# Order of loads and of VectorE's splits in the setup of a fused cross-attention and mixture-of-experts kernel

**Profile.** How to read it: one execution, slowest core, us unless ns; L and a number is a source line. 1 busy time by engine, 2 the same in 40 slices (tenths; PEclk the granted TensorE clock), 3 DMA queues, 4 the chain that set the end, 5 groups by cost and what they waited for, 6 DMA issues and landing times.

```text
span 1361.0 us, 27015 instructions
## 1 busy us (share of the span) xinstructions
PE 1252.1 (92%) x7540; PEld 961.7 (71%) x7541; DVE 960.1 (71%) x2149; ACT 893.8 (66%) x1874; POOL 373.4 (27%) x580
## 2 busy tenths in 40 slices
PE   5928999999888899999999999999996999999997
PEld 4927888888666567767777677777774666787775
DVE  5517888888678888888888888888885673433332
ACT  3303444444348789999999999999995783334332
POOL 0002222222200011310213102130005174667775
PEclk9878999999899999999999999999999898999999
DMA  5055777777665247455674555744559677887874
GB/s 185 14 171 176 277 259 252 267 261 254 237 171 137 60 135 171 86 126 140 159 170 85 125 138 153 179 83 127 134 122 251 243 188 185 242 190 131 143 139 59
DMA packets 114301, 225.28 MB, mean 166 GB/s; under 512 B 27627, under 2 KB 35963, under 8 KB 111941
## 3 DMA queue, kind: packets, MB, share of 16 engines
q1 hardware_dynamic: 86517, 181.76, 44.4%
q0 software_dynamic: 26624, 42.04, 17.2%
q10 hardware_dynamic: 1104, 0.81, 0.2%
HBM read 89.72 MB, written 77.75 MB: 123 GB/s over the span
## 4 chain that ended last, share of the span: by engine, by line
PE 72%; DVE 7%; DMA 7%; ACT 5%; issue 4%; SPq 3%; another core or an unknown queue 1%; POOL 1%; POOLq 1%; DVEq 0%; ACTq 0%
PE banks L237 14%; PE banks L239 13%; PE banks L238 13%; PE banks L1241 8%; PE banks L1222 8%; PE banks L1200 7%; DMA out_dram<-plain,score_bias 4%; ACT plain L928 2%; ACT banks L921 2%; DVE plain L1761 2%; SPq L417 2%; PE banks L1330 1%; PE banks L1070 1%; PE banks L1108 1%
## 5 line engine op out<-in xcount | busy, mean ns | idle before, releaser
L237 PE MATMUL banks<-parts 128*128 128x512 f32 (+8 forms) x1036 | 418.4, 404 | 29.7 <-DVE parts L1542 7.4
L239 PE MATMUL banks<-parts 128*128 128x512 f32 (+8 forms) x1036 | 398.4, 385 | 0.0
L238 PE MATMUL banks<-parts 128*128 128x512 f32 (+8 forms) x1036 | 397.9, 384 | 0.0
L1761 DVE TENSOR_REDUCE plain<-banks 128x1 f32<-128x512 f32 x512 | 339.9, 687 | 72.8 <-PE banks L1200 54.8
L921 ACT ACTIVATE banks<-banks,plain 128x512 f32<-128x512 f32 x512 | 345.1, 679 | 15.5 <-DVE plain L1761 15.2
L928 ACT ACTIVATE plain<-banks 128x1024 f32<-128x1024 f32 x256 | 265.8, 1038 | 45.7 <-PE banks L1222 40.4
L237 PEld LDWEIGHTS banks<-parts 128*128 128x128 f32 (+2 forms) x1036 | 198.9, 192 | 79.0 <-issue 18.3
L239 PEld LDWEIGHTS banks<-parts 128*128 128x128 f32 (+2 forms) x1036 | 197.6, 191 | 39.1
L238 PEld LDWEIGHTS banks<-parts 128*128 128x128 f32 (+2 forms) x1036 | 199.0, 192 | 28.6
L1200 PE MATMUL banks<-parts 96*128 96x512 f32 x512 | 181.2, 405 | 0.2 <-issue 0.2
L1222 PE MATMUL banks<-parts 104*128 104x512 f32 x512 | 176.0, 425 | 2.6 <-ACT plain L928 2.6
(11 more groups left out here) (193 smaller groups left out, 1532.0 us busy)
## 6 DMA issues: line engine op xcount, KB each, us to landing
parts<-parts SPq DMA_DIRECT2D x385, 128.0 KB, 2.4
parts<-h_turned SPq DMA_DIRECT2D x46, 512.0 KB, 6.2
experts_split<-parts SPq DMA_DIRECT2D x32, 512.0 KB, 4.1
h_turned<-parts SPq DMA_DIRECT2D x32, 512.0 KB, 2.9
parts<-experts_split SPq DMA_DIRECT2D x8, 2048.0 KB, 9.1
plain<-in_x_dram SPq DMA_DIRECT2D x32, 256.0 KB, 4.1
plain<-in_L_ffn_W_experts_dram SPq DMA_DIRECT2D x32, 256.0 KB, 4.2
out_dram<-plain SPq DMA_DIRECT2D x32, 256.0 KB, 2.8
```

The lines of the kernel that those rows point to most:

```text
L237: pe.matmul(out, stat[0], mov[0], start=first, stop=False)
L238: pe.matmul(out, stat[0], mov[1], start=False, stop=False)
L239: return pe.matmul(out, stat[1], mov[0], start=False, stop=last)
L1761: dve.tensor_reduce(nmx[:, k, t:t + 1], bank[SB[t]][:], AX.X, ALU.max, negate=True).then_inc(q["f_max"], 1)
```

**Starting point.**

| what | value |
|---|---|
| median of three runs | 1365.55 us (1362.95 to 1366.89) |
| the profiled execution's own time | 1362.68 us |
| its span in the trace | 1361.0 us |
| TensorE busy in the span | 1252.1 us (92%) |
| VectorE, ScalarE busy | 960.1 us (71%), 893.8 us (66%) |
| TensorE busy from 60 to 80 us | 17.95 of 20 us |
| TensorE busy from 80 to 100 us | 0.00 of 20 us |
| TensorE busy from 120 to 140 us | 19.96 of 20 us |

**Computes.**

```python
def xattn(h, ext):            # h = layernorm(x), ext = ctx
    q = h @ Wq + bq
    k_tok, v_tok = h @ Wk + bk, h @ Wv + bv
    k_ext, v_ext = ext @ Wk + bk, ext @ Wv + bv
    scores = concat([einsum('bsh,bsh->bs', q, k_tok)[..., None],
                     einsum('bsh,beh->bse', q, k_ext)], -1)
    probs = softmax(scores)
    return probs[..., :1] * v_tok + einsum('bse,beh->bsh', probs[..., 1:], v_ext)

def ffn(h):                   # h = layernorm(x)
    q, k, v = split_heads(h @ W_qkv + b_qkv, 16)
    attn_out = softmax(q @ k.T / sqrt(32)) @ v
    combine = top2_of(softmax(h @ W_gate + b_gate))
    return attn_out + einsum('bsef,bse->bsf', einsum('bsd,edf->bsef', h, W_experts) + b_experts, combine)

x = x + xattn(layernorm(x), ctx)
x = x + ffn(layernorm(x))
```

**Patch.**

- The rows of bq and bk are loaded on SyncE's queue, behind the weights Wq and Wk, instead of ScalarE's; the other small loads stay on ScalarE's queue and now share one semaphore. ScalarE starts with a small activation of its own.
- The expert chunks 0 and 1 are loaded once the bias rows are used up, and w_qkv (3 MB) once the staged weights are, both ahead of the twelve stores of `vext`; they stood behind them.
- VectorE makes the low parts of N as soon as each high part is there. The dot products with the bias rows, the low parts of Wv, of the column c1 and of the gate weights move between and behind them, in part into the loop over G. ScalarE's order follows. TensorE waits for the last of these ahead of the projected rows.

```diff
--- before.py
+++ after.py
@@ -402,12 +402,21 @@
 
             setup_weights(wq, 0, "in_wq")
             setup_weights(wk, 1, "in_wk")
+            sp.dma_start(raw[0], bq.rearrange("(a n) -> a n", a=1).broadcast_to([P, D])).then_inc(q["in_bias"], 16)
+            sp.dma_start(raw[1], bk.rearrange("(a n) -> a n", a=1).broadcast_to([P, D])).then_inc(q["in_bias"], 16)
             sp.dma_start(est[0:E, :, :], ctx.rearrange("b e d -> e b d")).then_inc(q["in_ctx"], 16)
             setup_weights(wv, 2, "in_wv")
             for t in range(T):
                 sp.dma_start(xin[:, t, :], x_t[t]).then_inc(q[f"x_in{t}"], 16)
 
-
+            def load_chunk(e, c):
+                sp.dma_start(raw[c % 2], w_exp[bass.ds(e, 1), c * P:(c + 1) * P, :].rearrange("e p n -> p (e n)")).then_inc(q[f"ws_in{c % 2}"], 16)
+
+            sp.wait_ge(q["w_ready"], 2 * C + 1)
+            load_chunk(0, 0)
+            load_chunk(0, 1)
+            sp.wait_ge(q["w_ready"], 2 * C + 3)
+            sp.dma_start(wraw, w_qkv.rearrange("(c p) n -> p c n", p=P)).then_inc(q["in_wqkv"], 16)
             for i in range(VE_TILES):
                 sp.wait_ge(q["set_free"], n_ve + i + 1)
                 at_row, end = ve_cols(i)
@@ -416,8 +425,6 @@
                     n = min(W - w, end - at_row)
                     sp.dma_start(full(vext_rows[w:w + n, :, b, :]), full(staged[i][at_row - VE_ROWS * i:at_row - VE_ROWS * i + n])).then_inc(q["in_vext"], 16)
                     at_row += n
-            sp.wait_ge(q["set_free"], n_end)
-            sp.dma_start(wraw, w_qkv.rearrange("(c p) n -> p c n", p=P)).then_inc(q["in_wqkv"], 16)
             sp.dma_start(bqk[:], b_qkv.rearrange("(c p) -> p c", p=P)[:, 0:2 * C], allow_slow_non_contiguous=True).then_inc(q["in_fb"], 16)
             sp.dma_start(bvf[:], b_qkv.rearrange("(a n) -> a n", a=3)[2:3, :].broadcast_to([P, D])).then_inc(q["in_fb"], 16)
 
@@ -429,9 +436,6 @@
             def fetch_turned(b):
                 for t in range(T):
                     sp.dma_start(fT_in[:, t], ft_dram[b * T + t]).then_inc(q[f"f_in{t}"], 16)
-
-            def load_chunk(e, c):
-                sp.dma_start(raw[c % 2], w_exp[bass.ds(e, 1), c * P:(c + 1) * P, :].rearrange("e p n -> p (e n)")).then_inc(q[f"ws_in{c % 2}"], 16)
 
             def store_chunk(e, c):
                 sp.wait_ge(q["ws_lo"], e * C + c + 1)
@@ -461,8 +465,6 @@
                         turned_out(b * T + t - 1, t + T - 1)
 
             sp.dma_start(be_dram, b_exp.rearrange("(a e) n -> a (e n)", a=1)).then_inc(q["in_wv"], 16)
-            load_chunk(0, 0)
-            load_chunk(0, 1)
             tiles(0, True, True)
             with sp.Fori(1, B - 1) as b:
                 tiles(b, True)
@@ -760,11 +762,11 @@
 
         @block.scalar
         def _(act):
+            act.wait_ge(q["made_consts"], 3)
+            act.activation(fence[:, 7:8], cst[:, 0:1], ACT.Identity)
             act.wait_ge(q["in_wq"], 16)
-            act.dma_start(raw[0], bq.rearrange("(a n) -> a n", a=1).broadcast_to([P, D])).then_inc(q["in_bias"], 16)
-            act.dma_start(raw[1], bk.rearrange("(a n) -> a n", a=1).broadcast_to([P, D])).then_inc(q["in_bias"], 16)
-            act.dma_start(gws[:], w_gate.rearrange("(c p) n -> p c n", p=P)).then_inc(q["in_bias"], 16)
-            act.dma_start(bv_all[:], bv.rearrange("(a n) -> a n", a=1).broadcast_to([P, D])).then_inc(q["in_bias"], 16)
+            act.dma_start(gws[:], w_gate.rearrange("(c p) n -> p c n", p=P)).then_inc(q["in_bg"], 16)
+            act.dma_start(bv_all[:], bv.rearrange("(a n) -> a n", a=1).broadcast_to([P, D])).then_inc(q["in_bg"], 16)
             act.dma_start(bg_all[:], b_gate.rearrange("(a n) -> a n", a=1).broadcast_to([P, NE])).then_inc(q["in_bg"], 16)
 
             def hi(n, out, src, bias=0.0):
@@ -776,24 +778,23 @@
             for m in range(C):
                 hi(n_wkT + m, wkT[0][:, m, :], bank[C + m][:])
             hi(n_N, N[0][:, N_ORDER[0], :], bank[N_ORDER[0]][:])
-            act.wait_ge(q["in_bias"], 64)
-            act.copy(gw[:, :, 0], gws[:]).then_inc(q["w_hi"], 1)
+            hi(n_N + 1, N[0][:, N_ORDER[1], :], bank[N_ORDER[1]][:])
             act.wait_ge(q["in_wv"], 16)
             for c in range(2):
                 act.copy(wvp[0][:, c], wst[2][:, c]).then_inc(q["w_hi"], 1)
-            hi(n_N + 1, N[0][:, N_ORDER[1], :], bank[N_ORDER[1]][:])
+            hi(n_N + 2, N[0][:, N_ORDER[2], :], bank[N_ORDER[2]][:])
             for c in range(2, C):
                 act.copy(wvp[0][:, c], wst[2][:, c]).then_inc(q["w_hi"], 1)
-            act.wait_ge(q["made_ones"], 3)
-            for c in range(C):
-                act.wait_ge(q["w_ready"], c + 1)
-                act.activation(c1rep[0][:, c, :], ones[:], ACT.Identity, scale=c1[:, c:c + 1]).then_inc(q["w_hi"], 1)
-            for i in (2, 3):
-                hi(n_N + i, N[0][:, N_ORDER[i], :], bank[N_ORDER[i]][:])
+            hi(n_N + 3, N[0][:, N_ORDER[3], :], bank[N_ORDER[3]][:])
             for b in range(B):
                 hi(n_eT + b, eT[0][:, :, b * W:b * W + E], bank[C + b % C][:, 0:C * W].rearrange("p (c w) -> p c w", c=C)[:, :, 0:E])
             for i, m in enumerate(N_ORDER[1:]):
                 hi(n_A + i, A[0][:, m, m * P:D], bank[m][:, m * P:D])
+            act.wait_ge(q["w_ready"], C)
+            for c in range(C):
+                act.activation(c1rep[0][:, c, :], ones[:], ACT.Identity, scale=c1[:, c:c + 1]).then_inc(q["w_hi"], 1)
+            act.wait_ge(q["in_bg"], 48)
+            act.copy(gw[:, :, 0], gws[:]).then_inc(q["w_hi"], 1)
             for k in range(2 * C):
                 m, f = k // 2, k % 2
                 act.wait_ge(q["set_staged"], 2 * k + 3)
@@ -1169,7 +1170,7 @@
                         for item in BEFORE[2 * t:2 * t + 2]:
                             opening(item)
 
-            pe.wait_ge(q["w_ready"], 3 * C + 3)
+            pe.wait_ge(q["w_ready"], 4 * C)
             for i in range(VE_TILES):
                 ve(i)
                 if i == 3:
@@ -1384,32 +1385,26 @@
                 m = N_ORDER[i]
                 lo(n_N + i, N[1][:, m, :], bank[m][:], N[0][:, m, :]).then_inc(q["set_free"], 1)
 
-            dve.wait_ge(q["in_bias"], 64)
-            for c in range(C):
-                row_dots(c1, wst[1][:, c, :], raw[0], c, c)
             n_lo(0)
-            for c in range(C):
+            dve.wait_ge(q["in_bias"], 32)
+            for i in range(1, 3):
+                for c in (2 * i - 2, 2 * i - 1):
+                    row_dots(c1, wst[1][:, c, :], raw[0], c, c)
+                n_lo(i)
+            for c in range(2):
                 row_dots(c2, wst[0][:, c, :], raw[1], c, C + c)
-            row_dots(bq_bk, raw[0], raw[1], 0, 2 * C)
-            n_lo(1)
-            dve.wait_ge(q["w_hi"], 1 + C)
-            dve.tensor_tensor(wvp[1], wst[2], full(wvp[0]), ALU.subtract).then_inc(q["w_ready"], 1)
-            dve.tensor_tensor(gw[:, :, 1], gws[:], full(gw[:, :, 0]), ALU.subtract).then_inc(q["w_ready"], 1)
-            dve.wait_ge(q["w_hi"], 1 + 2 * C)
-            for c in range(C):
-                dve.scalar_tensor_tensor(out=c1rep[1][:, c, :], in0=ones[:], scalar=c1[:, c:c + 1], in1=full(c1rep[0][:, c, :]),
-                                         op0=ALU.mult, op1=ALU.subtract).then_inc(q["w_ready"], 1)
-            n_lo(2)
             n_lo(3)
-            dve.wait_ge(q["set_free"], n_N + 1)
             dve.tensor_copy(A_pair[:, :, C - 1, (C - 1) * P:D], full(N_pair[:, :, C - 1, (C - 1) * P:D])).then_inc(q["set_staged"], 1)
-            dve.wait_ge(q["w_ready"], 3 * C + 3)
             for b in range(B):
                 cols = slice(b * W, b * W + E)
                 lo(n_eT + b, eT[1][:, :, cols], bank[C + b % C][:, 0:C * W].rearrange("p (c w) -> p c w", c=C)[:, :, 0:E],
                    eT[0][:, :, cols]).then_inc(q["set_free"], 1)
             for i, m in enumerate(N_ORDER[1:]):
                 lo(n_A + i, A[1][:, m, m * P:D], bank[m][:, m * P:D], A[0][:, m, m * P:D]).then_inc(q["set_free"], 1)
+            for c in range(2, C):
+                row_dots(c2, wst[0][:, c, :], raw[1], c, C + c)
+            dve.wait_ge(q["w_ready"], 2 * C)
+            dve.tensor_tensor_reduce(x1[:, 1, :], raw[0], raw[1], 1.0, 0.0, ALU.mult, ALU.add, bq_bk[:]).then_inc(q["w_ready"], 1)
             def g_lo(k):
 
                 m, f = k // 2, k % 2
@@ -1426,8 +1421,18 @@
                                   ALU.add).then_inc(q["set_staged"], 1)
                 dve.wait_ge(q["set_staged"], 2 * k + 2)
                 dve.tensor_scalar(staging[:, :, E:W], staging[:, :, E:W], c1[:, m:m + 1], None, ALU.add).then_inc(q["set_staged"], 1)
+                if k in (1, 3):
+                    dve.wait_ge(q["w_hi"], k + 1)
+                    dve.tensor_tensor(wvp[1][:, k - 1:k + 1], wst[2][:, k - 1:k + 1], full(wvp[0][:, k - 1:k + 1]), ALU.subtract).then_inc(q["w_ready"], 1)
+                if k in (5, 6):
+                    dve.wait_ge(q["w_hi"], 2 * C)
```

(7 more changed lines are left out.)

**Predicted.** The setup-to-tile seam was taken as bound by SyncE's queue. Stores from near 54 us, 24 us long plus a few us of delay, land at 79 to 87 us; of 25 to 33 us gained, 27 gives 1338.5 us, range 1330 to 1347.

**Effect.**

| | before | after |
|---|---|---|
| median | 1364.25 us (1358.44 to 1366.89) | 1341.42 us (1337.45 to 1344.97) |
| profiled execution: own time, span | 1362.68 us, 1361.0 us | 1344.97 us, 1343.3 us |

The forecast of 1338.5 us was 2.9 us too low, inside its range.

A forecast was written before the change was run, and what follows sets the result against it.

The forecast's parts named there:

- The main cause: Between setup and tiles: ScalarE's 32.0 us wait for the first chunk, loaded last on SyncE's queue, ends with early loads.
- The next gate: Behind the first chunk: the next chunk copy and first product with projected rows wait for the last store's landing.
- how long the stores take: SyncE's twelve stores of projected rows: 24 us, the last landing at 79 to 87 us.
- a collision of the early weights with the stores: Under the first stores: part of the weights' 20.1 us transfer may lie there, a few us of delay.
- A smaller term: the setup: Setup: TensorE's 6.8 us wait mostly returned, about 1.5 us lost to gate weights; stores start about 5 us earlier.
- A fear that did not come true: Early weights beside the first stores: a few us of delay; at the strongest, stores take twice 24 us, about 1370 us.
- The end: Behind the first product: TensorE is full, so the gain, taken as 27 us, stays until the end.

**Why the prediction held, and which of its terms did not.**

**The main cause, as forecast.** Between the setup and the tiles, ScalarE's first copy of an expert chunk stood 32.0 us, and with it the exponential behind it in ScalarE's order, because the chunk's load was last in SyncE's in-order queue, behind 23.9 us of stores of projected context rows and 11.8 us of a bias row that itself stood behind 3 MB of weights. With the loads ahead of the stores that wait is gone and the first product with the projected rows starts at 91.0 instead of 111.9 us. Moving the loads alone, without VectorE's new order, gave 19.8 of the 21.5 us by which the tile stage ends earlier, and a ratio of 0.989 against 0.984 for the whole, which their intervals do not tell apart. VectorE's order without the early loads had the wait back (30.8 us) and a ratio of 0.9985, not told apart from 1.

**The next gate, as forecast.** Behind the chunk the last store's landing holds the second chunk's copy and the first product; the trace shows both waiting for it, 13.1 and 10.7 us.

**The term that was mis-sized: how long the stores take.** The forecast took the 24 us in which SyncE issues the twelve stores for their whole duration, and let the last one land at 79 to 87 us. The issue did take 23.9 us, but the last landing came 34.2 us after the first issue, at 91.0 us. The queue's row tells when the issuing ends, not when the data is there. So the first product gained 20.9 us, not the 25 to 33 that were forecast. That the time still came out near the forecast is in part luck: from a start at 54 us and 24 us of stores, a gain of 27 us leaves about 7 us for a collision of the early weights with the stores, which did not occur, and this allowance covered most of the 10.3 us that the last landing came behind the end of the issue.

**Why the stores are slow.** From 60 to 64 us, while pieces of 47 and 31 rows were on the way, 0.07 of the DMA engines' time was busy, 1/16 being 0.0625, at 19 GB/s. At that rate these two pieces, 312 KB, would take 16.8 us by themselves, an estimate from that row. In the same kernel, with a piece of 78 rows on the way from 58.5 to 60 us, the share was 0.73 at 203 GB/s. The kernel before has the same slow stretch, 3.2 us behind its first store and without any early load, so it could have been read in its trace (the last three numbers are TensorE's granted clock, the share of the DMA engines that was busy, and GB/s):

```profile
62.00:66.00 4.00, 4.00 (x21) 3.21 (x20) 2.08 (x3) 0.81 (x2) 0.00 (x0) 1.00 0.07 19
```

With the same bytes cut at multiples of 16 rows, the rest of each piece by itself, the stretch from 60 to 64 us moved 126 GB/s at a share of 0.59, TensorE's wait for the stores was gone, and the kernel took 0.973 of the time before, 1.2 points under the change itself. So the way the stores were cut made them slow; that run had 21 pieces instead of 12, and sizes and number were not changed apart. The Trainium skill, "DMA: Bandwidth & Descriptors", section "Why a DMA increments its semaphore by 16 and not by 1", says that a transfer is spread over the largest number of engines, at most 16, that divides its slowest dimension on both sides. The share of 0.07 agrees with it, as 47 and 31 have no divisor from 2 to 16; the other shares do not test it as closely.

**A smaller term: the setup.** The forecast had the stores start 5 us earlier, near 54 us, after 1.5 us lost to a new wait for the gate weights' low part. That wait was 2.2 us, and in the profiled execution the stores began at 56.8 us, only 2.0 us earlier. In two runs of the same VectorE order with the weights loaded late they began at 54.0 and 53.8 us, as forecast. The 2.8 us against the first of them lie in two places. About 1.3 us were lost ahead of the wait, which TensorE reached at 47.9 us instead of 46.6 and 46.4; there its granted clock was 0.50 until 36 us, and until 34 us in the two runs. About 1.5 us were lost behind the wait, where the clock fell, so that the first tile of projected rows ran partly at 1.2 GHz and the first store came 6.7 us behind that tile's first product instead of 5.2. The changed kernel's stretch (the first number behind the comma is TensorE's busy time):

```profile
48.00:50.00 2.00, 0.00 (x0) 0.00 (x0) 1.86 (x6) 0.63 (x2) 0.00 (x0) 1.00 1.00 402
50.00:52.00 2.00, 1.90 (x5) 1.54 (x6) 1.37 (x5) 0.05 (x1) 0.47 (x3) 0.60 1.01 424
52.00:54.00 2.00, 2.00 (x6) 1.53 (x6) 0.00 (x0) 0.00 (x0) 0.60 (x2) 0.55 0.32 132
```

The same wait, 2.2 us in each, was followed by a fall in the run with the other cuts, whose weights are early too (first row), and by none in the two runs with late weights (the second row is one of them):

```profile
50.00:52.00 2.00, 2.00 (x6) 1.50 (x6) 0.85 (x3) 0.00 (x0) 0.88 (x4) 0.50 0.97 406
```

```profile
50.00:52.00 2.00, 2.00 (x11) 1.58 (x10) 0.26 (x3) 0.00 (x0) 1.08 (x4) 1.00 0.00 0
```

In both executions in which it fell, the 3 MB of weights were on the way during the wait. Two executions against two do not show whether they have a part in it or whether it is chance. In what was lost while the clock was at 0.50 until 36 us they have none: they were issued at 43.3 us.

**A fear that did not come true.** The forecast allowed for the early 3 MB of weights lying under the first stores. They landed at 54.5 us, ahead of the first store, and the stores took 34.2 us, as against 34.0 with only the loads moved, where the weights went out at 30.2 us. With the weights loaded late instead, the stores took 36.5 us to the last landing, the third chunk went out at 95.2 instead of 88.6 us, and the tile stage ended 2.6 us later: their early place gains a little.

**The end.** The 20.9 us at the first product became 21.5 us at the end of the tile stage and 22.8 us in the medians (17.7 us in the two profiled spans, whose self-attention differed by 2.6 us). That TensorE would be full behind the first product and keep the gain was right: it was busy 20.00 of the 20 us from 120 to 140 us. A shorter gain at the first product than forecast (20.9 for 27 us) is what set the time above the forecast. The gain was 4.2 us short of it, and the time only 2.9 us above, as the kernel before took 1.3 us less when the two were timed together (1364.25 for 1365.55 us).

**What to carry to other kernels.**

In an in-order queue, ask which transfer the first waiting engine needs and issue it ahead of bulk that waits for compute; then find the next gate, since the gain ends there (here 21 of 32 us). A transfer's cost is read at its landing, not at the end of its issue, and a low share of the DMA engines during a wait for data points to how the transfer is cut: the same bytes in more pieces, of multiples of 16 rows and their rests of 14 or 15, took at most 20.9 instead of 34.2 us.

**What was not expected of the hardware.**

Twelve transfers, 2.5 MB together, took 34.2 us from the first issue to the last landing, and for four of these the DMA engines moved 19 GB/s, while 21 transfers of the same bytes took at most 20.9 us. And the same TensorE wait of 2.2 us was followed by a fall of the granted clock to 0.50 for some three us in two executions, both with 3 MB of weights on the way beside it, and by no fall in two others; the fall cost about 1.5 us in the start of the stores.
